# Row sums of the odd attention steps taken along by ScalarE's exponentials, from step 17 on

## The diff under test

From step 17 on, each of the four exponentials of an odd step also writes the sum of its rows to `sum0`; VectorE's row sum of these steps is left out, and the reciprocal follows on the exponentials. The exponentials of odd steps from 19 on wait until the reciprocal of two steps earlier has read its sums.

```diff
+    SUMMED = 16
...
                         if i >= 4:
                             wait_full(act, ("pT0", i - 4))
+                        if i - 2 >= SUMMED:
+                            act.wait_ge(recip_ready, i - 1)
                         for h in range(HG):
+                            sums = {"accum_out": sum0[:, 1, h:h + 1]} if i >= SUMMED else {}
                             last = nc.scalar.activation(p0[i % 4][:, h, :], ps(("s0", i))[:, SK * h:SK * (h + 1)],
-                                                        ACT.Exp, bias=negmax[:, 1, h:h + 1])
+                                                        ACT.Exp, bias=negmax[:, 1, h:h + 1], **sums)
...
-                    link(nc.vector.tensor_reduce(sum0[:, j % 2, :], p0[j % 4], AX, ALU.add))
+                    if j % 2 == 0 or j < SUMMED:
+                        link(nc.vector.tensor_reduce(sum0[:, j % 2, :], p0[j % 4], AX, ALU.add))
```

## The computation

```python
B, SQ, _ = x.shape                     # 8, 128, 128
SK = context.shape[1]                  # 120
xn = _layernorm(x, ln_gamma, ln_beta)
q = (xn @ w_q).reshape(B, SQ, NUM_HEADS, DIM_HEAD)
...
scores = jnp.einsum('bqhd,bkhd->bhqk', q * SCALE, k)
attn = jax.nn.softmax(scores, axis=-1)
out = jnp.einsum('bhqk,bkhd->bqhd', attn, v).reshape(B, SQ, INNER)
out = out @ w_out + b_out
return out * jnp.tanh(gate[0])
```

## Where the time went without the edit

| what | value |
|---|---|
| median of 3 runs | 296.71 us (296.35 to 296.98) |
| profiled execution: its own time, its span | 296.79 us, 295.1 us |
| busy over the span: TensorE, VectorE, ScalarE, GpSimd | 94%, 65%, 55%, 33% |
| busy between 100 and 110 us: TensorE, VectorE, ScalarE, GpSimd | 9.59, 9.62, 7.15, 4.12 us |
| busy between 121 and 140 us: TensorE, VectorE | 18.73, 9.76 us of 19 |
| row sums L851, 32 of them | 20.6 us, 643 ns each |
| share of the row sums in the chain of waits, 76 to 121 us | 14.2% |
| TensorE's transposes L1186 waiting for GpSimd's L649, 80 to 121 us | 2.0 us, 3 times, longest 1.0 us |
| granted TensorE clock | 1.00 |

### Its profile

The page is one execution under the profiler, slowest core; times in us unless marked ns, Lnnn a source line. Parts: engine busy times, 40 slices in busy tenths (PEclk is TensorE's granted clock), DMA queues, the critical chain, the costliest instruction groups (busy, mean ns, idle before and its releaser), DMA issues.

```text
span 295.1 us, 6253 instructions
## 1 busy us (share of the span) xinstructions
PE 276.8 (94%) x2157; PEld 238.8 (81%) x2157; DVE 190.4 (65%) x605; ACT 161.0 (55%) x350; POOL 96.2 (33%) x144
## 2 busy tenths in 40 slices
PE   1999999799989999999999999999999999999996
PEld 0477876588878787888988898889779899999986
DVE  2798969578899998446767477637767532432106
ACT  2394339878867767332652544777336321666470
POOL 1168004558865444000571113100102710155520
PEclk9999999999999999999999999999999999999999
DMA  7792100079900000090000000000000158811132
GB/s 182 223 306 25 5 0 2 1 202 264 175 17 2 1 2 0 7 317 4 0 2 0 0 3 0 1 2 0 2 0 12 45 189 260 243 36 40 38 98 71
DMA packets 20430, 20.49 MB, mean 69 GB/s; under 512 B 2001, under 2 KB 14953, under 8 KB 20400
## 3 DMA queue, kind: packets, MB, share of 16 engines
q1 hardware_dynamic: 18992, 18.09, 22.2%
q0 software_dynamic: 1120, 1.88, 3.0%
q10 hardware_dynamic: 288, 0.13, 0.2%
HBM read 15.86 MB, written 4.24 MB: 68 GB/s over the span
## 4 chain that ended last, share of the span: by engine, by line
PE 69%; DVE 17%; issue 4%; POOL 4%; DMA 2%; ACT 2%; SPq 0%; DVEq 0%; POOLq 0%
PE bank L1257 12%; PE bank L1436 10%; PE bank L1230 7%; PE bank L1231 7%; PE bank L1232 7%; PE bank L1417 5%; PE bank L1424 5%; DVE xhat_sb L914 4%; PE bank L1215 3%; DVE sum_sb L851 3%; PE bank L1175 3%; POOL p_sb L649 2%; DMA ctx_tok_sb<-in_ctx 2%; PE bank L1186 2%; DVE negmax_sb L840 2%
## 5 line engine op out<-in xcount | busy, mean ns | idle before, releaser
L792 ACT ACTIVATE hT_sb<-bank,cols_sb 128x512 f32<-128x512 f32 x72 | 48.7, 688 | 57.9 <-PE bank L1232 57.4
L649 POOL TENSOR_TENSOR p_sb<-p_sb,recip_sb 128x480 f32<-128x480 f32 x32 | 31.6, 987 | 45.5 <-DVE recip_sb L854 45.5
L1152 DVE SCALAR_TENSOR_TENSOR x_sb<-bank,wts_sb,x_sb 128x128 f32<-128x128 f32 x96 | 27.1, 344 | 24.8 <-PE bank L1436 16.9
L1257 PEld LDWEIGHTS bank<-we_sb,hT_sb 128*128 128x128 f32 x320 | 37.3, 192 | 1.3 <-issue 0.5
L1257 PE MATMUL bank<-we_sb,hT_sb 128*128 128x128 f32 x320 | 38.0, 276 | 0.0
L701 POOL TENSOR_TENSOR rstd_sb<-veps_sb,minus_half_sb 128x4 f32<-128x4 f32 (+1 forms) x11 | 11.0, 998 | 64.3 <-DVE veps_sb L906 64.0
L1436 PE MATMUL bank<-w_sb,hT_sb 128*128 128x128 f32 x256 | 31.5, 276 | 0.0
L1436 PEld LDWEIGHTS bank<-w_sb,hT_sb 128*128 128x128 f32 x256 | 30.4, 192 | 1.2 <-issue 0.4
L802 ACT ACTIVATE p_sb<-bank,bias_t_sb 128x128 f32<-128x128 f32 x60 | 17.0, 369 | 16.4 <-PE bank L1417 16.4
L692 POOL DMA_INDIRECT ys_hbm<-w_kv_sb,targets_sb x15 | 14.4, 957 | 30.8 <-DVE w_kv_sb L823 30.5
L1186 PE MATMUL bank<-ident_sb,p_sb 128*120 128x128 f32 x128 | 19.7, 279 | 3.1 <-POOL p_sb L649 2.8
(11 more groups left out here) (215 smaller groups left out, 602.3 us busy)
## 6 DMA issues: line engine op xcount, KB each, us to landing
xs_hbm<-col_rows_sb SPq DMA_DIRECT2D x1, 2145.0 KB, 16.6
we_sb<-in_L_ffn_We SPq DMA_DIRECT2D x1, 2048.0 KB, 8.9
w_sb<-in_L_ffn_We SPq DMA_DIRECT2D x8, 256.0 KB, 3.3
w_after_sb<-in_L_ffn_We SPq DMA_DIRECT2D x7, 256.0 KB, 3.6
w_kv_sb<-in_L_xattn_w_kv SPq DMA_DIRECT2D x2, 512.0 KB, 6.7
w_sb<-in_L_ffn_w SPq DMA_DIRECT2D x1, 1024.0 KB, 10.8
w_kv_sb<-xs_hbm SPq DMA_DIRECT2D x15, 65.0 KB, 3.2
x_sb<-in_x SPq DMA_DIRECT2D x1, 512.0 KB, 7.2
```

What stands on the lines that cost most here:

```text
L649: nc.gpsimd.tensor_tensor(p0[j % 4], p0[j % 4], recip0[:, j % 2, :].unsqueeze(2) .broadcast_to([128, HG, SK]), ALU.mult).then_inc(probs_re ...
L792: nc.scalar.activation(hT[:, u % 2, c, :], ps(item)[:, :], ACT.Relu if n == 1 else ACT.Silu, bias=cols[:, col:col + 1]).then_inc(read(item ...
L1152: last = nc.vector.scalar_tensor_tensor(out=x[:, b, :], in0=ps(key)[:, C * i:C * (i + 1)], scalar=w, in1=x[:, b, :], op0=ALU.mult, op1=ALU ...
L1257: last = nc.tensor.matmul(ps(key)[:, C * i:C * (i + 1)], hT[:, unit_at[(n, p, e)] % 2, c, 128 * i:128 * (i + 1)], we2[:, e, c, :], start=( ...
```

## Expected

TensorE was taken to set the end, so only its gaps could be won: 1.05 us less about 0.2 for ScalarE's price, some 0.9 us, giving 295.8 us, with 8 chances in 10 between 294.8 and 296.7.

## Measured

The edit hardly moved the run time (-0.41%).

The changed kernel takes 295.78 us (median of 7 runs, 294.70 to 296.02) against 296.82 us before in the same runs: ratio 0.9959, 95% interval 0.9945 to 0.9973. The medians lie 1.04 us apart; by the ratio it is 1.2 us, or 0.4% faster.

A forecast was written before the change was run, and what follows sets the result against it.

The forecast's parts named there:

- only TensorE's gaps can be won: Odd steps 17 to 31: TensorE sets the end, so time falls only by its gaps, 2.0 us of waiting for probabilities.
- the gap ahead of step 19's transposes: TensorE's 0.44 us wait at 90.71: the row sum lay directly ahead of the reciprocal, so moving it closes the wait.
- step 29's gap of 0.61 us: TensorE's wait at 114.10: its row sum lay directly ahead of the reciprocal, and 0.64 us less covers it.
- the gap of step 18: TensorE's 0.98 us wait at 87.54, in an even step whose sum stays: an emptier VectorE does not shorten it.
- The tie to the update of x: Step 18's chain starts where VectorE's update of x at 83.47 waits for TensorE.
- the two gaps of steps 19 and 29: TensorE's waits of 0.44 us at 90.71 and 0.61 us at 114.10, both covered: 1.05 us gained.
- ScalarE's price: Exponentials with sums: 0.36 us more per odd step, 2.9 in all, mostly lost in idle time; about 0.2 deducted.
- the delay behind step 23: The matmul at 97.03 already waits for the copy behind step 23's exponentials, so up to 0.3 us comes back.
- The new wait of the exponentials for an earlier reciprocal: Always met, as VectorE passes that reciprocal before the maxima that the exponentials need.
- The path by which the time could have come out slower: Every second pair hands TensorE 0.36 us, four times, against 1.05: 297.1 us; slower by over 0.2% given 0.09.

## Afterwards

### Why the prediction held in the total, and where its steps failed

The main cause: TensorE, which sets the end, waited in the second half of the first attention for probabilities that VectorE's row sums made late, and the change takes eight such sums of 643 ns from VectorE. The stage is measured from the third to the seventh of VectorE's updates of x, one for each batch entry. With the sums left out and nothing put in their place, it fell by 1.67 us, from 36.59 to 34.92. With ScalarE adding them up it fell by 1.21 us. The kernel took 295.78 us against 296.82 before, ratio 0.9959; 295.8 was forecast.

Point by point:

- That only TensorE's gaps can be won, not the 5.1 us of VectorE's work, was right: with the sums left out, 1.67 us came of it. If VectorE had set the pace, each sum would have been worth its time, up to 5 us.
- That the gap ahead of step 19's transposes, 0.44 us, goes because its sum lies directly ahead of its reciprocal was right. With the sums of steps 19 and 29 alone moved it closed. With the sums of six other steps moved, and not those of 19 and 29, that gap stayed at 0.44 us.
- The same reason for step 29's gap of 0.61 us failed. With six other sums moved, VectorE still added up step 29, and the gap was gone. Before the change VectorE was behind from about step 23 on: its timeline shows no wait from 93.55 to 114.59 us, and it came late to the updates of x at 102.52 and 112.80. With the other sums moved, it waited 0.68 and 0.17 us for TensorE at these updates, so it had caught up. With 19 and 29 alone moved the gap closed too, but step 31 then waited 0.37 us for its own sum, behind exponentials for which VectorE itself had waited 1.33 us. So step 29's gap came of a backlog on VectorE, and not of its own sum alone.
- That the gap of step 18, whose sum stays, cannot shrink from its 0.98 us failed by a little: it went to 0.83 us. The tie to the update of x is as argued, but behind that update a small VectorE instruction took 0.17 us instead of 0.33, as it no longer ran during a GpSimd instruction (below).
- The forecast counted as its return only the two gaps of steps 19 and 29, 1.05 us. They brought 0.51 and 0.71 us, a little more than their length, and step 18 the 0.15. The transposes of steps 23 and 24 also came 0.18 and 0.20 us earlier, which the list of waits does not show. In the timeline before, GpSimd's product for step 24 runs from 100.67 to 101.66 and the transposes start 0.14 us behind it, with hardly any idle time of TensorE on the page:

```profile
100.67 0.99 POOL L649 TENSOR_TENSOR p_sb<-p_sb,recip_sb 128x480 f32<-128x480 f32 x1 [1.50 <-DVE recip_sb L854]
...
101.80 0.62 PE L1186 MATMUL bank<-ident_sb,p_sb 128*120 128x128 f32 x4
```

- ScalarE's price was right in its source: 1.48 us for four exponentials against 1.12, and the copies behind them hold up the value product. Its size of 0.2 us on the path was too small: 0.46 us, the stage with the sums on ScalarE (35.38) against that with no such sums (34.92). The forecast saw the delay behind step 23 (0.22 us measured) and not the second behind step 31 (0.32 us). With no sums on ScalarE these two were 0.02 and 0.03 us. The new wait of the exponentials for an earlier reciprocal cost nothing, as forecast: between 79 and 121 us they waited once, 0.2 us, for VectorE's maxima.
- The path by which the time could have come out slower, each second pair of steps handing its 0.36 us to TensorE, four times in all, did not happen: two handed on 0.22 and 0.32 us, and the price was 0.46 us and not 1.44. With ScalarE's sums added and VectorE's kept, the kernel took 297.06 against 297.01 us of the kernel before in the same runs, ratio 1.0006 (0.9993 to 1.0019).

So the total came out by two errors that partly cancel: the return was 1.67 us where 1.05 was counted, the price 0.46 where 0.2 was. The stage gives 1.21 us net; 0.9 was forecast, and the medians lie 1.04 us apart. That the median came within 0.02 us of the forecast is luck. The price also depends on what else waits: ScalarE's sums cost 0.12 us in the stage when VectorE kept its own, and 0.46 beside the relief. Without the relief, the value product behind step 23 also came 0.20 us later, but step 23's transposes, late by VectorE's sums anyway, made that up.

In the Trainium skill, Perfetto Trace Analysis, "Optimizing Scalar/DVE Operations", it is said that moving some work to ScalarE may make sense where VectorE is saturated. The trace agrees: VectorE was busy 9.62 of 10 us between 100 and 110 us, and the move brought 1.21 us.

### What to carry to other kernels

Where an engine is nearly full but another one sets the end, moving work off it is worth the other one's gaps, not the work moved; sum up those gaps, the short ones too where a start follows its releaser at a constant distance. In this kernel a gap behind a backlog (step 29) closed by relief ahead of it, and a gap behind a fresh dependency (step 19) only when the instruction in its own chain went. Closing one gap shows the next wait, so follow the chain two steps farther before choosing which instances to move. Price a cost in the state that the change leaves: ScalarE's sums were nearly free while VectorE held everything up and cost nearly four times as much once it did not.

### What the runs showed of the hardware

A short VectorE instruction took twice as long when it began during a GpSimd instruction. Step 18's variance instruction (2 values for each partition) before the change, and then after it, each with the GpSimd instruction nearest to it in the timeline:

```profile
84.23 0.73 POOL L640 TENSOR_TENSOR w_lo_sb<-w_sb,w_hi_sb 128x256 fp32r<-128x256 f32 x1
...
84.66 0.33 DVE L906 TENSOR_SCALAR veps_sb<-mv_sb 128x2 f32<-128x2 f32 x1
```

```profile
82.69 0.73 POOL L641 TENSOR_TENSOR w_lo_sb<-w_sb,w_hi_sb 128x256 fp32r<-128x256 f32 x1
...
83.56 0.17 DVE L911 TENSOR_SCALAR veps_sb<-mv_sb 128x2 f32<-128x2 f32 x1
```

Before, it ends at 84.99, just behind GpSimd's 84.96; after, GpSimd has ended at 83.42 and the instruction takes 0.17 us. That accounts for the 0.15 us that step 18's gap lost. All six profiles go with it: 0.33 or 0.34 us and a gap of 0.98 or 0.99 us in the three kernels in which VectorE keeps the sum of step 17, 0.17 us and 0.83 or 0.84 us in the three in which it doesn't. The next instruction of this kind begins in the middle of a GpSimd product in all six, and takes 0.40 us and ends 0.02 us behind it in all six (96.07 against 96.05 before the change). A cast of 128x512 goes the same way, 0.73 or 0.74 us begun in the middle of a GpSimd product and 0.43 begun near its end. The Trainium skill, SBUF — State Buffer, "Who interferes with whom", states that VectorE and GpSimd share a port pair as an exclusive lock, and that VectorE's copy, cast and tensor_scalar can contend for it. The ends at 84.99 against 84.96 and 96.07 against 96.05 agree with waiting for a lock, though no run here tested it by itself.

A row sum read out of ScalarE's accumulator is recorded with about 0.21 us, but four exponentials with it take 0.36 us longer, 0.09 each: most of the recorded time lies under the next exponential.
